# Sorted edge list cleared and loaded as 112 rows instead of 109, and self-loop products two to a group over 28 groups instead of seven over eight

## What was changed

The list is cleared and loaded as 112 rows (`BGROUPS`, 109 rounded up to a multiple of 16), and the PSUM layout of the transposes has 112 columns, of which the copies take 109. The products of the self-loops go two to a group (`LSTEP`) over the first 28 groups (`LGOES`) of hop 1. The chunk ends of hop 1 follow a new function, `first_sums_at`, at `at + 28 + int(6.5 * c)`; those of hop 2 stay. The loops' one-hots all lie in `dst_all` and at the start of `w_all`.

```diff
+BGROUPS = 16 * -(-TGROUPS // 16)
-LSTEP = LTILES // GT
-SBLK = TGROUPS * P
+LSTEP = 2
+LGOES = LTILES // LSTEP
+SBLK = BGROUPS * P
...
+def first_sums_at(k, at):
+
+    for c in range(FULL - 1):
+        if k == at + LGOES + int((PACE - 2) * c):
+            return c, c % 2
+    return None, None
...
-        sort_back = work[0:TGROUPS, 0:GT * P * 2]
+        sort_back = work[0:BGROUPS, 0:GT * P * 2]
...
-        loop_lo_hot = [dst_all[:, u * P:(u + 1) * P] for u in range(LSTEP - 1)] + [w_all[:, 0:P]]
-        loop_hi_hot = w_all[:, P:P + LSTEP * NT].rearrange("p (u b) -> p u b", u=LSTEP)
+        loop_lo_hot = [dst_all[:, u * P:(u + 1) * P] for u in range(LSTEP)]
+        loop_hi_hot = w_all[:, 0:LSTEP * NT].rearrange("p (u b) -> p u b", u=LSTEP)
...
-            clear = sorted_dram[0:SBLK, :].rearrange("(a b) w -> a (b w)", a=TGROUPS)
+            clear = sorted_dram[0:SBLK, :].rearrange("(a b) w -> a (b w)", a=BGROUPS)
             for k in range(GT):
-                sp.dma_start(clear[:, k * D:(k + 1) * D], zeros[0:TGROUPS, :]).then_inc(zeros_stored, 16)
+                sp.dma_start(clear[:, k * D:(k + 1) * D], zeros[0:BGROUPS, :]).then_inc(zeros_stored, 16)
...
-            sp.dma_start(sort_back, sorted_dram[0:SBLK, :].rearrange("(a b) w -> a (b w)", a=TGROUPS)).then_inc(sort_in, 16)
+            sp.dma_start(sort_back, sorted_dram[0:SBLK, :].rearrange("(a b) w -> a (b w)", a=BGROUPS)).then_inc(sort_in, 16)
...
             def hop1_step(k):
-                if k == GT:
-                    sp.wait_ge(loop_mm, GT)
+                if k == LGOES:
+                    sp.wait_ge(loop_mm, LGOES)
                     sp.dma_start(support_tail, table[0][FULL * CN:ROWS, :]).then_inc(support_back, 16)
                     support_load(0)
-                c, q = chunk_at(k, 2)
+                c, q = first_sums_at(k, 2)
...
             def loop_scales():
-                dve.wait_ge(loop_mm, GT)
+                dve.wait_ge(loop_mm, LGOES)
...
             def hop1_step(k):
                 group(0, k, hop1_sum)
-                if k < GT:
+                if k < LGOES:
                     loop_hots(k)
-                if k == GT:
+                if k == LGOES:
                     loop_scales()
-                c, q = chunk_at(k, 1)
+                c, q = first_sums_at(k, 1)
...
-                    mm = pe.transpose(ps[:, 2 * v + k // 4, (k % 4) * TGROUPS:(k % 4 + 1) * TGROUPS], pairs[:, k, :, v],
-                                      ident[0:TGROUPS, 0:TGROUPS])
+                    mm = pe.transpose(ps[:, 2 * v + k // 4, (k % 4) * BGROUPS:(k % 4 + 1) * BGROUPS], pairs[:, k, :, v],
+                                      ident[0:BGROUPS, 0:BGROUPS])
...
             def hop1_step(k):
                 hop_group(0, k)
-                if k < GT:
+                if k < LGOES:
                     pe.wait_ge(loop_hot, k + 1)
                     for u in range(LSTEP):
                         mm = pe.matmul(bank(4, NT), loop_lo_hot[u], loop_hi_hot[:, u, :], start=(k == 0 and u == 0),
-                                       stop=(k == GT - 1 and u == LSTEP - 1))
+                                       stop=(k == LGOES - 1 and u == LSTEP - 1))
                     mm.then_inc(loop_mm, 1)
```

More of the change, by code:

```diff
@@ L106 @@
 assert GROUPS == 2 * RING * CHUNKS and BT * BINS == TILES and BATCH * BATCHES == TILES and BT % BATCH == 0
-assert BT * P + NK * (SLOT - 1) <= REG * P * SLOT and TGROUPS <= P and BT % 2 == 0
-assert SLOT == GT and HGROUPS % 6 == 0 and 8 + int(PACE * (FULL - 1)) < HGROUPS and LSTEP * GT == LTILES
+assert BT * P + NK * (SLOT - 1) <= REG * P * SLOT and BGROUPS <= P and BT % 2 == 0
+assert SLOT == GT and HGROUPS % 6 == 0 and 8 + int(PACE * (FULL - 1)) < HGROUPS - 1 + 1 and LGOES + int((PACE - 2) * (FULL - 2)) + 1 >= int(PACE * (FULL - 1)) and LSTEP * LGOES == LTILES
 def over_chunks(eng, step):
@@ L394, in gnn @@
         loop_lo_i, loop_hi_i = kept(LTILES).bitcast(I32), dst_all[:, TILES - LTILES:TILES].bitcast(I32)
-        assert (LSTEP - 1) * P <= TILES - LTILES and P + LSTEP * NT <= 2 * D and at[0] <= TILES and (CT - 1) * D <= TILES
+        assert LSTEP * P <= TILES - LTILES and LSTEP * NT <= 2 * D and at[0] <= TILES and (CT - 1) * D <= TILES
         ps = ctx.enter_context(nc.psum_tensor("ps", [P, 8, 512], F32))
@@ L965, in _ @@
                 last = act.copy(w_by_place[:, 4 * b:4 * b + 4, :],
-                                bank(2 + b, 4 * TGROUPS).rearrange("p (k g) -> p k g", k=4))
+                                bank(2 + b, 4 * BGROUPS).rearrange("p (k g) -> p k g", k=4)[:, :, 0:TGROUPS])
             last.then_inc(w_back, 1)
@@ L1404, in _ @@
                 last = dve.tensor_copy(back_by_place[:, 4 * b:4 * b + 4, :],
-                                       bank(b, 4 * TGROUPS).rearrange("p (k g) -> p k g", k=4))
+                                       bank(b, 4 * BGROUPS).rearrange("p (k g) -> p k g", k=4)[:, :, 0:TGROUPS])
             chain(last)
```

## The program it belongs to

```python
h = relu(layernorm(x))
support = h @ weight
h1 = segment_sum(edge_val[:, None] * support[edge_col], edge_row, 6250)   # hop 1
h2 = segment_sum(edge_val[:, None] * h1[edge_col], edge_row, 6250)        # hop 2
x = x + relu(hop_w[0] * h1 + hop_w[1] * h2 + h)
h = relu(layernorm(x))
agg = segment_sum(h[src], dst, 6250)
y = (1 + eps) * h + agg
# then four dense layers 256-512-1024-512-256 with batch norm and elu between
out = x + mlp(y)
```

## The kernel as it stood

| | |
|---|---|
| median of 3 runs | 4419.12 us (4416.27 to 4419.65) |
| profiled execution, its own time | 4418.62 us |
| span of its profile | 4417.1 us |
| mean granted clock of TensorE | 0.917 |
| busy: PE, DVE, ACT, POOL | 3246.5, 1862.5, 794.4, 2575.1 us |

### Its profile

One profiled execution on the slowest core, in us unless ns is written; L12 is line 12 of the kernel. 1 busy time (PEld: TensorE's weight loads), 2 busy tenths in 40 slices (PEclk: granted clock), 3 DMA queues, 4 the chain that ended last, 5 costly groups with the idle time before them and its releaser, 6 DMA issues. The chain is left out here.

```text
span 4417.1 us, 47228 instructions
## 1 busy us (share of the span) xinstructions
PE 3246.5 (73%) x15687; PEld 2699.8 (61%) x15687; DVE 1862.5 (42%) x4596; ACT 794.4 (18%) x1957; POOL 2575.1 (58%) x2612
## 2 busy tenths in 40 slices
PE   5879477777777767777777764666666666998998
PEld 4379365555555555656556654555555555887887
DVE  5799243333333333333333331222222224556766
ACT  4079000000000000000000000000000001555657
POOL 0067467777777767777777757777777774001000
PEclk9989699999999989999999997787887887999999
DMA  4000133333334343333333344433333332224323
GB/s 137 7 4 6 49 100 114 114 118 117 113 113 123 113 94 109 107 108 113 108 107 113 107 97 139 120 105 105 105 105 105 105 105 83 99 90 135 98 63 116
DMA packets 207547, 437.96 MB, mean 99 GB/s; under 512 B 45818, under 2 KB 126134, under 8 KB 207262
## 3 DMA queue, kind: packets, MB, share of 16 engines
q0 software_dynamic: 121856, 324.04, 25.9%
q1 hardware_dynamic: 85515, 111.70, 7.7%
HBM read 376.07 MB, written 59.50 MB: 99 GB/s over the span
## 5 line engine op out<-in xcount | busy, mean ns | idle before, releaser
L1983 PE MATMUL ps<-work 128*128 128x256 f32 x6528 | 1556.6, 394 | 529.0 <-DMA work<-table_hop,idx 526.2
L819 POOL DMA_INDIRECT work<-table_hop,idx x1632 | 1581.7, 969 | 581.4 <-issue 513.1
L1983 PEld LDWEIGHTS ps<-work 128*128 128x128 f32 x6528 | 1246.6, 196 | 834.3 <-DMA work<-table_hop,idx 356.6
L864 POOL DMA_INDIRECT work<-table_gin,idx x832 | 791.2, 951 | 284.2 <-issue 230.4
L2067 PE MATMUL ps<-work 128*128 128x128 f32 x3328 | 572.2, 343 | 409.8 <-DMA work<-table_gin,idx 380.4
L2067 PEld LDWEIGHTS ps<-work 128*128 128x128 f32 x3328 | 526.8, 249 | 479.6 <-DMA work<-table_gin,idx 330.4
L1462 DVE TENSOR_SCALAR work<-iota,w_hi,edge_buf 128x256 f32<-128x256 bf16 x1632 | 548.8, 410 | 1.7 <-issue 1.1
L1634 DVE TENSOR_TENSOR sum_b<-sum_b,ps 128x256 f32 x104 | 43.9, 422 | 800.1 <-PE ps L2067 800.1
L975 ACT COPY idx<-w 128x8 int32<-128x8 int32 x204 | 40.0, 197 | 1871.8 <-PE ps L1983 1871.1
L1474 DVE TENSOR_TENSOR big<-big,ps 128x512 f32 x102 | 70.1, 688 | 676.7 <-PE ps L1983 676.7
L1474 DVE TENSOR_TENSOR sum_b<-sum_b,ps 128x512 f32 x102 | 70.1, 688 | 673.8 <-PE ps L1983 673.8
(11 more groups left out here) (246 smaller groups left out, 2678.6 us busy)
## 6 DMA issues: line engine op xcount, KB each, us to landing
work<-table_hop,idx POOLq DMA_INDIRECT x1632, 2.8
z_dram<-sum_b SPq DMA_DIRECT2D x24, 964.0 KB, 4.1
sum_b<-z_dram SPq DMA_DIRECT2D x24, 964.0 KB, 5.2
work<-table_gin,idx POOLq DMA_INDIRECT x832, 2.8
big<-x SPq DMA_DIRECT2D x12, 512.0 KB, 6.0
table_hop<-work SPq DMA_DIRECT2D x12, 512.0 KB, 2.9
table_hop<-sum_b SPq DMA_DIRECT2D x12, 512.0 KB, 3.5
x_dram<-big SPq DMA_DIRECT2D x12, 512.0 KB, 3.4
```

Of the source, the lines that this page charges most:

```text
L819: pool.indirect_dma_start(hop_rows[:, par, t, :], None, table[n], bass.IndirectOffsetOnAxis(idx[:, k % HR, t:t + 1], 0)).then_inc(rows_in[ ...
L864: pool.indirect_dma_start(rows[:, par, t, :], None, table[2], bass.IndirectOffsetOnAxis(idx[:, q, t:t + 1], 0)).then_inc(rows_in[par][half ...
L1983: mm = pe.matmul(ps[:, HWIN * par + b, 0:D], hot[:, par, t, b * P:(b + 1) * P], hop_rows[:, par, t, :], start=(t == 0), stop=(t == GT - 1))
```

## Expected

The prediction took POOL's gathers to set the pace of the two hops, the longest stage. Savings of 17.7 + 31.0 + 21.7 = 70.4 us from 4418.6 gave 4348 us, range 4343 to 4367, chance of the forecast 0.79.

## Measured

Run time went down by 1.5%.

| | before | after |
|---|---|---|
| median | 4419.39 us (4 runs, 4416.27 to 4422.53) | 4351.68 us (4 runs, 4348.37 to 4354.81) |
| ratio after to before | | 0.9847, 95% interval 0.983 to 0.9864 |
| profiled execution, span | 4418.62, 4417.1 us | 4354.81, 4353.3 us |
| first gather of hop 1 at | 505.98 us | 456.06 us |
| end of hop 1 (scaling of the weights) at | 1578.79 us | 1509.04 us |

The changed kernel is 67.7 us (1.5%) faster. Timed once more, beside the kernel before, it took 4347.10 us (median of five) against 4417.49, 70.4 us less. The forecast was 4348 us, 70.4 us less.

What follows compares the result with a forecast made beforehand.

Steps and rivals of the forecast that it cites:

- Term A: Clearing of the list on SP's queue at the start: eight short zero stores would save 17.7 us, bounds 0 to 17.7.
- the step that counted from the copy at 50.00 us: Layer norm: four steps of 4.33 us after ACT's copy give 67.32 us; that copy starts at 84.99, so 17.7 us lost.
- the stall: Layer norm: ACT's third copy of support waits 15.95 us for a store queued on SP behind the zero stores.
- Term B: Load of sorted_edges before hop 1: 36.2 us would become 5.2, saving 31.0 us, 26.6 to 33.3 by the ends.
- the nearest row: Trace row used to size the 112-row load: a load over 128 rows, 964 KB landing in 5.2 us.
- Term C: Self-loops in hop 1: two to a group, POOL is no longer held up by PE, saving 21.7 us; lower end 3.3.
- I take full clock: PE in the 28 loop groups: clock 1.00, so a group takes 9.41 us, below POOL's 10.17.
- rival 1: PE's clock falls in the 28 groups and PE becomes the bound: loops gain 3.3 us, time 4367; chance 0.12.
- The chunk ends: Hop 1's eleven chunk ends at later steps, with the same instructions: nothing to either side, within 2 us.
- Rivals 2 to 4: In order: another bound at start, 4366, chance 0.04; 112 rows on one DMA engine, 4397, 0.03; handshake not shrinking, 4439, 0.02.
- a mixture: Whole kernel: a mixed outcome that ends within 0.2% of the time before; chance 0.01.

## Looking back

### Why the prediction was right, point by point

**Term A, forecast 17.7 us, measured 19.3.** The mechanism is the forecast one, shown by the clearing alone. It was sized 1.6 us too small, at the step that counted from the copy at 50.00 us. In the profile of before, the first copy was later than in any of the ten other profiles (45.67 us against 41.88 to 44.26); the two kernels of the experiments with the slow clearing wait 17.7 us in place of 15.95, and end the wait at about the same time (69.69 and 70.19, against 69.94). In these three SP's queue sets the end of the stall whatever comes ahead of it, so a late start was hidden in the profile of before. With the stall gone it isn't. Over all profiles the load is issued at 462.98 to 463.67 us in the three with the slow clearing and at 441.26 to 444.37 in the eight others, 20.3 us earlier in the mean.

**Term B, forecast 31.0, measured 30.7.** The 5.2 us taken from the nearest row were 5.47. That 112 rows spread over all engines was taken from loads of 128 rows; the runs with 110, 111 and 112 rows now show what decides.

**Term C, forecast 21.7, measured some 19.** From the first gather to the end of hop 1, four kernels with seven in a group (before, and those with 112 rows, the clearing or the load alone) took 1072.8, 1070.4, 1069.7 and 1070.3 us; five with two in a group (after, its repeat, the loops alone, 111 and 110 rows) 1053.0, 1050.1, 1050.7, 1050.6 and 1053.6. The means are 1070.8 and 1051.6, 19.2 us apart. The forecast counted all of POOL's gaps as gain, and they are gone. POOL's gathers of hop 1, before (440 to 1567 us) and after (440 to 1497 us): busy us, mean ns, idle us:

```profile
L819 POOL DMA_INDIRECT work<-table_hop,idx x816 | 788.1, 966 | 315.6 <-issue 269.6 <-ACT idx L975 44.1 <-PE ps L1983 1.8
...
L829 POOL DMA_INDIRECT work<-table_hop,idx x816 | 789.3, 967 | 263.3 <-issue 246.7 <-ACT idx L985 13.5 <-PE ps L1993 3.0
```

Without the wait for the first gather, the idle time fell by 21.7 us, in the means of the four and the five too. But the gathers themselves took 1.9 us more in the mean (787.4 and 789.3 us), and 0.5 us went behind the last one. The term was 2.5 us too large because it left the length of the gathers as it was; why they grew was not tried. The wait of PE was forecast at 1.57 us and is 1.57.

**The clock, half right.** "I take full clock" failed in part: the clock dropped to 0.50 four times between 516 and 571 us, with waits for the one-hots no longer than 1.60 us, and four of the six groups there took 8.82 us as rival 1 had it. Its price did not come. A slow group lasted up to 10.91 us (526.32 - 515.41, the starts of the loop products), above POOL's pace, but two of the six ran at full clock and lasted 9.29 each, below it. The six together took 62.2 us where POOL needs 61.0, and POOL, ahead of PE by its buffer of two groups, shows no gap. The prediction did not count this head start; it charged rival 1 with all 27 groups. That the drops were so few was not forecast and is luck in so far as nothing in the trace of before could tell it.

**The chunk ends, forecast nothing.** In the profiles the gain was 70.7 us at the sums of the eleventh group and 69.8 at the end of hop 1, so all that lies between them, with every chunk end but the first of the kernel before, is worth 1 to 2 us (at the sums of the thirteenth group the gain was 71.7).

**The sum.** 19.3 + 30.7 + 19.2 = 69.2 us, against 70.4 forecast and 67.7 and 70.4 measured. That the total is so near is in part luck: the first term was too small by 1.6 us, the third too large by 2.5. Rivals 2 to 4 fell by the runs with one part each. The chances add up to 1.01 with the 0.01 left for a mixture; one of them is 0.01 too large.

### What to carry to other kernels

Here a stretch in which no engine was busy and the DMA share was 1/16 was a DMA on one engine. On finding one, look at the number of rows on its outer dimension, and pad it to a multiple of 16, as 109 to 112 here. Such DMAs cost in two places here: where the data were awaited (30.7 us), and, for stores that nobody awaited yet, behind them in their queue (19.3 us). A wait between two engines inside a loop costs only what exceeds the pace of the engine that sets it; make it shorter, or take the result a step later.

### What the runs showed of the hardware beyond that

- A DMA over 109, 111, 110 and 112 rows ran on 1, 3, 11 and 16 of the engines; the Trainium skill, "DMA: Bandwidth & Descriptors", section "Why a DMA increments its semaphore by 16 and not by 1", has this as the largest number up to 16 that divides the slowest dimension of both sides, and all four agree. One or three engines moved 25 GB/s each, eleven or sixteen 20 each.
- SP's queue itself was held by DMAs on one engine: eight stores of 109 KB took 31.9 us of it, 0.37 the first and 4.66 the median one; with three engines eight such stores held it 11.2 us, with sixteen 3.9.
- The granted clock of PE did not follow the length of its idle gaps alone. With seven loops to a group, gaps of 3.11 us, it dropped to 0.50 about once in each of the eight groups. In the 14 groups with four, gaps of 2.18 us, it did not drop from 468.5 us on. In the 28 groups with two, gaps of 1.6 us and less, it dropped four times in the first profile of the change, twice in the second, and once, once and four times in the three other kernels with these groups (the loops alone, 111 and 110 rows). Why is left open.
